# Graph attention over eight batches: residual, head statistics, scaling and gamma per half batch of 2048 elements, not per head of 512

## The diff under test

Six operations of VectorE that ran once for each head on 128x512 run once for each half batch on 128x2048: adding h, the head sums, centring, scaling, gamma, and, for the last half batch, adding x and beta. The squares and their sums run twice for each half batch, on 128x1024. The two tiny statistics steps of GpSimd take 32 values of each partition at once, not 8. `sq` holds half of a half batch, so the second squares wait for the first sums. The steps (n modulo 16) in which each one runs are new.

```diff
-        sq = sb("sq", [P, IT, E])
+        sq = sb("sq", [P, IT // 2, D])
...
-            def head_scale(k):
-                n = k * 2
-                pool.wait_ge(s2_made, k + 1)
-                pool.wait_ge(norm_made, k)
+            def head_scale(r):
+                n = r * 2
+                pool.wait_ge(s2_made, 2 * r + 2)
+                pool.wait_ge(norm_made, r)
...
-                if c == 1 and 0 <= k - 2 < U:
-                    head_mean(k - 2)
-                if c == 1 and 0 <= k - 3 < U:
-                    head_scale(k - 3)
+                if n % 16 == 5 and 21 <= n < NQ + 16:
+                    head_mean((n - 21) // 16)
+                if n % 16 == 9 and 25 <= n < NQ + 16:
+                    head_scale((n - 25) // 16)
...
-            def squares(k):
-                act.wait_ge(cent_made, k + 1)
-                act.wait_ge(s2_made, k)
-                act.activation(sq[:], att_of(k), ACT.Square).then_inc(sq_made, 1)
+            def squares(r, half):
+                act.wait_ge(cent_made, r + 1)
+                act.wait_ge(s2_made, 2 * r + half)
+                act.activation(sq[:], att[:, r % 2, half * 4:half * 4 + 4, :], ACT.Square).then_inc(sq_made, 1)
...
-                if c == 0 and 0 <= k - 3 < U:
-                    squares(k - 3)
+                if n % 16 in (7, 8) and 23 <= n < NQ + 10:
+                    squares((n - 23) // 16, n % 16 - 7)
...
-            def square_sums(k):
-                dve.wait_ge(sq_made, k + 1)
-                dve.wait_ge(r_step, 2 * k)
-                dve.reduce_sum(s_head[:, 1, :], sq[:], AX.X).then_inc(s2_made, 1)
-
-            def normalise(k):
-                dve.wait_ge(r_step, 2 * k + 2)
-                dve.tensor_tensor(att_of(k), att_of(k), over_e(r_head[:]), ALU.mult).then_inc(norm_made, 1)
+            def square_sums(r, half):
+                dve.wait_ge(sq_made, 2 * r + half + 1)
+                dve.wait_ge(r_step, 2 * r)
+                dve.reduce_sum(s_head[:, 1, half * 4 * H:(half + 1) * 4 * H],
+                               sq[:].rearrange("p t (h e) -> p (t h) e", h=H), AX.X).then_inc(s2_made, 1)
+
+            def normalise(r):
+                dve.wait_ge(r_step, 2 * r + 2)
+                dve.tensor_tensor(heads_of(r), heads_of(r), over_heads(r_head[:]), ALU.mult).then_inc(norm_made, 1)
...
-                if c == 1 and 0 <= k - 2 < U:
-                    add_h(k - 2)
-                if c == 2 and 0 <= k - 2 < U:
-                    centre(k - 2)
-                if c == 3 and 0 <= k - 3 < U:
-                    normalise(k - 3)
+                done = (n - 21) // 16
+                if n % 16 == 5 and 21 <= n < NQ + 16:
+                    add_h(done)
+                if n % 16 == 6 and 21 <= n < NQ + 16:
+                    centre(done)
+                if n % 16 == 11 and 21 <= n < NQ + 16:
+                    normalise(done)
                 if n < NQ:
                     keep_signs(n)
...
-                if c == 1 and 0 <= k - 2 < U:
-                    head_sums(k - 2)
-                if c == 1 and 0 <= k - 3 < U:
-                    square_sums(k - 3)
-                if c == 3 and 0 <= k - 3 < U:
-                    gain(k - 3)
-                if c == 3 and U - H <= k - 3 < U:
-                    add_last(k - 3)
+                if n % 16 == 5 and 21 <= n < NQ + 16:
+                    head_sums(done)
+                if n % 16 in (8, 9) and 21 <= n < NQ + 16:
+                    square_sums(done, n % 16 - 8)
+                if n % 16 == 11 and 21 <= n < NQ + 16:
+                    gain(done)
+                if n == NQ + 11:
+                    add_last(done)
                 if n < NQ:
                     other_signs(n)
```

More of the change, by code:

```diff
@@ L86, in main_path @@
         ln_scale = sb("ln_scale", [P, 1])
-        exponent = sb("exponent", [P, IT])
+        exponent = sb("exponent", [P, IT * H])
         xT = sb("xT", [P, 2, KD, 2 * P])
@@ L103, in main_path @@
         att = sb("att", [P, 2, IT, D])
-        sq = sb("sq", [P, IT, E])
+        sq = sb("sq", [P, IT // 2, D])
         scrap_h = sb("scrap_h", [P, 4 * D], BF16)
-        s_head = sb("s_head", [P, 2, IT])
-        m_head = sb("m_head", [P, IT])
-        r_head = sb("r_head", [P, IT])
+        s_head = sb("s_head", [P, 2, IT * H])
+        m_head = sb("m_head", [P, IT * H])
+        r_head = sb("r_head", [P, IT * H])
         bn_row = sb("bn_row", [P, IT, 6])
@@ L206, in over_t, with heads_of, over_heads @@
             return ap.unsqueeze(1).to_broadcast([P, IT, E])
+        def heads_of(r, t0=0, t1=IT):
+            return att[:, r % 2, t0:t1, :].rearrange("p t (h e) -> p (t h) e", h=H)
+        def over_heads(ap):
+            return ap.unsqueeze(2).to_broadcast([P, IT * H, E])
         def att_of(k):
@@ L319, in add_x @@
             def add_x(r):
-                pool.wait_ge(norm_step, 4 * r + 4)
+                pool.wait_ge(norm_step, r + 1)
                 pool.dma_start(att[:, r % 2, :, :], x_t[:, r, :, :], accum_op=ALU.add).then_inc(x_added[r % 2], 16)
@@ L333, in beta_last, with head_mean @@
                 pool.dma_start(xb, src, accum_op=ALU.add).then_inc(xb_made, 16)
-            def head_mean(k):
-                pool.wait_ge(s1_made, k + 1)
-                pool.wait_ge(cent_made, k)
+            def head_mean(r):
+                pool.wait_ge(s1_made, r + 1)
+                pool.wait_ge(cent_made, r)
                 pool.tensor_scalar(m_head[:], s_head[:, 0, :], -1.0 / E, 0.0, ALU.mult, ALU.add).then_inc(mean_made, 1)
-            def head_scale(k):
-                n = k * 2
-                pool.wait_ge(s2_made, k + 1)
-                pool.wait_ge(norm_made, k)
+            def head_scale(r):
+                n = r * 2
+                pool.wait_ge(s2_made, 2 * r + 2)
+                pool.wait_ge(norm_made, r)
                 pool.tensor_scalar(s_head[:, 1, :], s_head[:, 1, :], 1.0 / E, EPS_HEAD, ALU.mult, ALU.add)\
@@ L354, in row_scale @@
                 pool.wait_ge(r2_made, n + 1)
-                pool.tensor_tensor(r_row[:], v_row[:], exponent[:], ALU.pow).then_inc(r2_made, 1)
+                pool.tensor_tensor(r_row[:], v_row[:], exponent[:, 0:IT], ALU.pow).then_inc(r2_made, 1)
             for c in range(4):
@@ L390, in copy_h @@
                     act.wait_ge(hb_made, (b - 1) * 8)
-                    act.wait_ge(o_made, (b - 2) * UB + (H if m < IT else UB))
+                    act.wait_ge(o_made, (b - 2) * 2 + (1 if m < IT else 2))
                     act.wait_ge(lc_made, (b - 1) * 2)
@@ L562, in attend @@
                                          op0=ALU.max, op1=ALU.mult).then_inc(att_made, 1)
[L564 to L573, removed]
@@ L575, in centre @@
-            def centre(k):
-                dve.wait_ge(mean_made, k + 1)
-                dve.tensor_tensor(att_of(k), att_of(k), over_e(m_head[:]), ALU.add).then_inc(cent_made, 1)
-            def square_sums(k):
-                dve.wait_ge(sq_made, k + 1)
-                dve.wait_ge(r_step, 2 * k)
-                dve.reduce_sum(s_head[:, 1, :], sq[:], AX.X).then_inc(s2_made, 1)
-            def normalise(k):
-                dve.wait_ge(r_step, 2 * k + 2)
-                dve.tensor_tensor(att_of(k), att_of(k), over_e(r_head[:]), ALU.mult).then_inc(norm_made, 1)
@@ L588, in gain, with add_h @@
[L588 to L594, removed]
+            def add_h(r):
+                b, q = r // 2, r % 2
+                dve.wait_ge(att_made, 4 * r + 4)
+                dve.tensor_tensor(att[:, q, :, :], att[:, q, :, :], hs[:, b % 2, q * IT:(q + 1) * IT, 0:D], ALU.add)\
+                    .then_inc(o_made, 1)
@@ new lines, in head_sums, with centre @@
+            def head_sums(r):
+                dve.wait_ge(o_made, r + 1)
+                dve.wait_ge(mean_made, r)
+                dve.reduce_sum(s_head[:, 0, :], heads_of(r), AX.X).then_inc(s1_made, 1)
+            def centre(r):
+                dve.wait_ge(mean_made, r + 1)
+                dve.tensor_tensor(heads_of(r), heads_of(r), over_heads(m_head[:]), ALU.add).then_inc(cent_made, 1)
+            def square_sums(r, half):
[3 more added lines that the diff above has]
+                               sq[:].rearrange("p t (h e) -> p (t h) e", h=H), AX.X).then_inc(s2_made, 1)
@@ new lines, in normalise, with gain, add_last @@
+            def normalise(r):
+                dve.wait_ge(r_step, 2 * r + 2)
+                dve.tensor_tensor(heads_of(r), heads_of(r), over_heads(r_head[:]), ALU.mult).then_inc(norm_made, 1)
+            def gain(r):
+                dve.wait_ge(norm_made, r + 1)
+                gamma = gamma_bc[:].unsqueeze(1).to_broadcast([P, IT, D])
+                dve.tensor_tensor(att[:, r % 2, :, :], att[:, r % 2, :, :], gamma, ALU.mult).then_inc(norm_step, 1)
+            def add_last(r):
+                dve.wait_ge(norm_step, r + 1)
@@ L595, in add_last @@
                 dve.wait_ge(xb_made, 16)
```

(10 more changed lines are left out.)

## The program it belongs to

```python
h = jnp.einsum('bnd,hde->bhne', x, W)
e_src = jnp.einsum('bhne,hte->bhtn', h, a_src)
e_dst = jnp.einsum('bhne,hte->bhtn', h, a_dst)
...                                   # weight = mask * (e_src + e_dst)
weight = jax.nn.leaky_relu(weight, negative_slope=0.01)
weight = jnp.where(node_adj[:, None] == 0, NEG, weight)
attention = jax.nn.softmax(weight, axis=-1)
dst = jnp.einsum('bhij,bhje->bhie', attention, h) + bias[None, :, None, :]
out = jax.nn.relu(dst) + h
mu = out.mean(axis=-1, keepdims=True)
var = out.var(axis=-1, keepdims=True)
out = (out - mu) / jnp.sqrt(var + EPS) * ln_gamma[None, :, None, :] + ln_beta[None, :, None, :]
# heads side by side, then
return _layernorm(x + out, axis=-1)
```

## The kernel as it stood

| | |
|---|---|
| time, median of 3 (range) | 1456.01 us (1447.11 to 1465.63) |
| profiled execution: time / span | 1458.26 us / 1456.5 us |
| PE busy | 1231.1 us (85%) |
| VectorE (DVE) busy | 1343.0 us (92%), 2155 instructions |
| ScalarE (ACT) busy | 1252.1 us (86%) |
| GpSimd (POOL) busy | 478.7 us (33%) |
| granted TensorE clock, mean | 0.95 |
| chain that ended last | PE 52%, DVE 20%, issue 14%, ACT 8% |

### Profiler output for the unedited kernel

How to read it: one execution, slowest core, us unless ns; L and a number is a source line. 1 busy time by engine, 2 the same in 40 slices (tenths; PEclk the granted TensorE clock), 3 DMA queues, 4 the chain that set the end, 5 groups by cost and what they waited for, 6 DMA issues and landing times.

```text
span 1456.5 us, 73059 instructions
## 1 busy us (share of the span) xinstructions
PE 1231.1 (85%) x33312; PEld 1188.1 (82%) x33312; DVE 1343.0 (92%) x2155; ACT 1252.1 (86%) x1393; POOL 478.7 (33%) x325
## 2 busy tenths in 40 slices
PE   5699969989799897999889896998869899887980
PEld 4699969988698897989878886988868899887980
DVE  2698999999999999999999999999998989999986
ACT  2999998999799996999979998799968989888940
POOL 1003233432333432243243334244231342334332
PEclk9799989999899998999999999999999999989995
DMA  9634275574648554575736637566554755537151
GB/s 152 106 75 81 49 105 98 101 144 68 84 105 131 106 95 64 97 127 97 119 76 111 113 78 103 105 107 126 76 79 97 121 95 79 87 75 133 47 89 59
DMA packets 112274, 140.51 MB, mean 96 GB/s; under 512 B 5264, under 2 KB 102672, under 8 KB 111952
## 3 DMA queue, kind: packets, MB, share of 16 engines
q0 software_dynamic: 66032, 66.07, 40.6%
q1 hardware_dynamic: 44960, 67.84, 14.2%
q10 hardware_dynamic: 960, 1.70, 0.4%
HBM read 219.09 MB, written 17.17 MB: 162 GB/s over the span
## 4 chain that ended last, share of the span: by engine, by line
PE 52%; DVE 20%; issue 14%; ACT 8%; DMA 3%; POOL 2%; DVEq 0%; SPq 0%; ACTq 0%; POOLq 0%
PE acc L753 45%; ACT s L427 7%; PE hp L735 6%; DVE gn L515 4%; DVE gn L510 4%; POOL s_head L344 1%; DMA att<-scratch_beta 1%; DVE vh L649 1%; DVE v L642 1%; DVE met_adj L523 1%; DVE s_head L582 1%; DVE att L656 1%; POOL r_head L347 1%; DVE bn_row L627 1%; DVE att L568 1%
## 5 line engine op out<-in xcount | busy, mean ns | idle before, releaser
L753 PEld LDWEIGHTS acc<-vh,gn 128*128 128x128 fp8e4 x32768 | 1100.5, 99 | 205.0 <-issue 186.8
L753 PE MATMUL acc<-vh,gn 128*128 128x65 f16 x32768 | 1116.3, 196 | 174.9 <-issue 142.5
L427 ACT ACTIVATE s<-sbc,lc 128x1024 int8<-128x1024 f32 x1024 | 1084.7, 1144 | 26.6 <-DVE gn L510 20.5
L510 DVE TENSOR_TENSOR gn<-s,m 128x2048 uint16<-128x2048 uint16 x256 | 311.3, 1216 | 5.1 <-ACT s L427 4.2
L515 DVE TENSOR_TENSOR gn<-gn,m 128x2048 uint16<-128x2048 uint16 x256 | 312.3, 1220 | 2.4
L338 POOL TENSOR_SCALAR m_head<-s_head 128x8 f32<-128x8 f32 x64 | 13.3, 208 | 824.2 <-DVE s_head L573 824.2
L344 POOL TENSOR_SCALAR s_head<-s_head 128x8 f32<-128x8 f32 x64 | 173.3, 2708 | 27.2 <-DVE s_head L582 27.2
L347 POOL TENSOR_TENSOR r_head<-s_head,exponent 128x8 f32<-128x8 f32 x64 | 144.1, 2252 | 5.3
L735 PE MATMUL hp<-wa,xT 128*128 128x264 f32 x448 | 128.2, 408 | 4.8 <-issue 2.6
L393 ACT ACTIVATE hs<-hp 128x264 f32<-128x264 f32 x128 | 49.4, 386 | 86.5 <-PE hp L735 85.9
L649 DVE TENSOR_TENSOR vh<-v,vh 128x520 f16<-128x520 f32 x128 | 83.5, 693 | 27.0 <-ACT vh L436 27.0
(11 more groups left out here) (56 smaller groups left out, 590.2 us busy)
## 6 DMA issues: line engine op xcount, KB each, us to landing
m<-in_adjT POOLq DMA_DIRECT2D x64, 512.0 KB, 13.0
sbc<-scratch_rows SPq DMA_DIRECT2D x64, 512.0 KB, 5.3
out<-att SPq DMA_DIRECT2D x16, 1024.0 KB, 5.4
att<-in_x POOLq DMA_DIRECT2D x15, 1024.0 KB, 10.2
att<-scratch_beta POOLq DMA_DIRECT2D x15, 1024.0 KB, 9.8
xT<-in_xT SPq DMA_DIRECT2D x56, 256.0 KB, 3.4
gn<-in_xT ACTq DMA_DIRECT2D x3, 512.0 KB, 5.7
m<-in_x SPq DMA_DIRECT2D x1, 1024.0 KB, 7.9
```

The lines of the kernel that those rows point to most:

```text
L427: ins = act.activation(s8[:, n % S_SLOTS, j, :], sbc[:, k % SBC_SLOTS, :], ACT.Sign, bias=nd, scale=-1.0)
L510: dve.tensor_tensor(u16(gn[:, n % GN_SLOTS, 0, :, :]), u16(s8[:, n % S_SLOTS, :, :]), u16(mask_of(n)), ALU.bitwise_and).then_inc(and_made, 1)
L753: ins = pe.matmul(out[:, f * E1:(f + 1) * E1], mask, vh[:, h, j, f, part, :], start=(j == 0 and it % 3 == 0 and f == 0 and part == 0), sto ...
```

## Forecast, written ahead of the run

VectorE was taken to bound the kernel. 1456 - 39 (saving) + 65 (handshake) + 17 (power) + 12 (end) = 1511 us, lowered to 1503 us for idle falling together; range 1465 to 1540 us.

## On the chip

Change in run time: +3.7%.

The changed kernel takes 1510.1 us in the median of four executions (1509.35 to 1511.95); the kernel before takes 1456.18 us in the median of four. The ratio to the kernel before is 1.0371, with a 95% interval of 1.0305 to 1.0438: 3.7% slower.

A forecast was written before the change was run, and what follows sets the result against it.

The forecast's parts named there:

- idle that falls together: Whole kernel: some added idle coincides with waits already there, so the forecast is 1503 us, not the sum of 1511.
- the handshake: Step 8: second squares wait for VectorE's first sums, delaying step 9's signs; about 4.5 us idle times 15, plus 65 us.
- VectorE sets the pace: Whole kernel: VectorE is busy 1343 of 1456.5 us, so time added or saved in its stream moves the end.
- The saving of 39 us: VectorE's merged operations: 17 fewer instructions at 0.14 us save 2.4 us a half batch, 39 us in all.
- The power's plus of 17 us: GpSimd's power on 32 values takes 6 to 9 us; VectorE's wait grows from 17.7 to about 35 us.
- The end: Last half batch, nothing beside it: its chain takes about 26 us where the last head took 13, plus 12 us.
- The other side: Step 8 lag absorbed by TensorE's four buffers, power cost unchanged: about 1422 us; chance of over 2% faster 0.11.

## Afterwards

### Why the prediction was right in direction and total, and in which terms it was not

The forecast was 1503 us with a range of 1465 to 1540 us, from terms that add up to 1511 us, less 8 us for idle that falls together. Measured were 1510.1 us, against 1456.18 us before.

**The main cause is the handshake that the half-sized buffer of squares makes between ScalarE and VectorE.** The prediction named it: ScalarE may start the second squares only after VectorE has summed the first, in step 8, and the signs of step 9 come behind them. It expected some 4.5 us of idle VectorE in each of 15 half batches, 65 us. The timelines show 66.1 us there, against 6.7 us before: 59.4 us more. Two runs show it as a cause. The kernel before, with nothing changed but a wait of ScalarE for VectorE at this place, took 1509.22 us. That it comes so near to the changed kernel's 1510.1 us is in part chance: it idles 51.4 us in step 8 and 14.1 us more than before at the DMA that adds beta. And with GpSimd's power (the inverse root) cut in two parts of 16 values, so that it hardly holds anything up, the kernel took 1506.72 us with one small buffer of squares and 1459.86 us with a second one: the handshake costs 46.9 us. That is less than its idle time, since without it VectorE idles 22.0 us more in steps 1 to 4 of 16, most of it for signs and for TensorE's buffers. It does not take a lower TensorE clock: the mean granted clock fell from 0.95 to 0.932 in the changed kernel, but the kernel before with the wait alone is as slow at 0.945.

**VectorE sets the pace.** Right: in the kernel before it was idle for 113.5 us of 1456.5 and almost never waited for TensorE, and 63.2 us more of idle time with 10.0 us less work made the span 53.2 us longer.

**The saving of 39 us was mis-sized; it is 10.0 us.** The prediction priced each instruction saved at 0.14 us, from the durations of single instructions of two kinds (411 ns for a statistics instruction on 256 elements, 686 ns for a multiplication on 512). In durations it was nearly right: added up over the whole trace they fell by 37.5 us (1498.2 to 1460.7). But an instruction that does not wait starts before the recorded end of the one ahead, and this overlap fell too, by 27.5 us (155.2 to 127.7); what is left is 10.0 us. In the end of the kernel before, one of 512 elements begins 0.60 us after the one ahead of it:

```profile
1412.03 0.69 DVE L573 TENSOR_REDUCE s_head<-att 128x8 f32<-128x512 f32 x1
1412.63 0.68 DVE L582 TENSOR_REDUCE s_head<-sq 128x8 f32<-128x512 f32 x1
```

In the changed kernel one of 2048 elements takes 2.20 us from start to start:

```profile
722.58 1.22 DVE L516 TENSOR_TENSOR gn<-s,m 128x2048 uint16<-128x2048 uint16 x1
723.72 2.29 DVE L598 TENSOR_TENSOR att<-att,gamma_bc 128x2048 f32<-128x2048 f32 x1
725.92 1.22 DVE L521 TENSOR_TENSOR gn<-gn,m 128x2048 uint16<-128x2048 uint16 x1
```

So a merged operation saves 4 x 0.60 - 2.20 = 0.20 us, not 0.43, and all of them about 1.2 us a half batch, some 19 us. Part of that was given back where a small operation had stood between VectorE's two mask operations, `keep_signs` and `other_signs`, of which the second needs the result of the first: with an operation between them, as above, the next instruction begins 1.14 us after `keep_signs`; with none it is 1.25 us, and VectorE loses 0.1 us in five more steps of 16:

```profile
740.77 1.22 DVE L516 TENSOR_TENSOR gn<-s,m 128x2048 uint16<-128x2048 uint16 x1
742.02 1.23 DVE L521 TENSOR_TENSOR gn<-gn,m 128x2048 uint16<-128x2048 uint16 x1
```

This split fits the 10.0 us (19 - 16 x 5 x 0.11 = 10), but no run isolates it. The Trainium skill, VectorE: DVE Perf Modes, The DRAIN you can't avoid, says that the next operation does not start until the pipeline is empty, and that one which is not held starts earlier. The trace agrees with the second part: the next one starts 0.08 us before the recorded end where there is no dependence, and 0.03 us after it where there is one.

**The power's plus of 17 us was wrong for the changed kernel: VectorE's wait for it fell by 3.3 us.** The prediction let VectorE's wait for the power grow from 17.7 to about 35 us. That the power's length grows with the number of values was right: 6.3 us for 32 values against 2.36 for 8, and 5.43 against 1.64 undisturbed. But the wait was 14.4 us, not 35. The step that failed is the sum of two delays as if they were independent. With the handshake taken away alone, by a second buffer of squares, the wait for the power rose to 45.4 us and the kernel gained only 15 us (1495.15); with the power cut in two as well it was at 1459.86. So the power costs 35.3 us without the handshake and 3.4 us beside it (1510.1 against 1506.72), and the two, which are 46.9 and 35.3 us when each is alone, cost 50.2 us together. The 35.3 and the 3.4 us compare different sessions, between which the kernel before moved by up to 5.5 us; by the ratios to before they are 28 us and nothing (1.0244 against 1.0053, 1.0371 against 1.0381).

The two idle times do not lie over each other: the handshake's comes ahead of the second sum, the power's behind it. What differs most is GpSimd's small scaling ahead of the power. It took 1.11 to 1.13 us in all half batches of the changed kernel but the last; with the handshake gone it took 4.60 us in seven of 16 and 2.85 us in six. From the second sum to the end of the power this is 33 us more in all, and VectorE's wait for the power grew by 31.0 us. In the seven half batches VectorE stands idle 0.50 us for ScalarE's high values during this stretch of the changed kernel, and goes on without a pause when the handshake is gone; the scaling then ends 0.07 us behind the first VectorE instruction that is followed by a pause. Why it is already over at 1.11 us in the changed kernel is left open. The Trainium skill, GPSIMD Engine Reference, Key points, says that GpSimd shares its SBUF interfaces with VectorE and contends with VectorE's instructions with two SBUF inputs; the trace agrees in that the same operation takes 0.22 us in the last half batch, where VectorE is idle.

**The end: 12 us predicted, 14.1 us measured.** The prediction gave the last half batch, which runs alone, 12 us more. From the last `weigh` (the first step of taking a head out of PSUM) to the end of the span the kernel before takes 35.8 us (1456.5 - 1420.7) and the changed one 49.9 us (1509.7 - 1459.8). Its serial part in the changed kernel:

```profile
1476.60 0.22 POOL L350 TENSOR_SCALAR s_head<-s_head 128x32 f32<-128x32 f32 x1 [7.15 <-DVE s_head L588]
1476.90 5.43 POOL L353 TENSOR_TENSOR r_head<-s_head,exponent 128x32 f32<-128x32 f32 x1
1482.37 2.29 DVE L593 TENSOR_TENSOR att<-att,r_head 128x2048 f32<-128x2048 f32 x1 [5.85 <-POOL r_head L353]
1484.70 2.29 DVE L598 TENSOR_TENSOR att<-att,gamma_bc 128x2048 f32<-128x2048 f32 x1
```

**The total was luck in part.** The sum of 1511 us lay close to the measured 1510.1 because mis-sized terms cancelled: 29 us too much saving against 20 us too much for the power and 6 us for the handshake. The measured terms (-10.0, +59.4, -3.3, +14.1) add up to 60.2 us, where the span grew by 53.2 us; the prediction had no term for VectorE's wait for the DMA that adds beta, which fell by 10.4 us.

**The other side**, 1422 us if TensorE's stock of buffers took the lag up, was ruled out by the kernel before with the wait alone: the stock of four took up little of it, and the time rose by 3.4%. Even with a second buffer of squares and the power in two parts the change gains nothing (ratio 1.0053). In the profile of that kernel the last `weigh` comes at 1412.3 us, 8.4 us earlier than before, and 48.3 us follow it, 12.5 us more than before: what is saved in the body is lost again where the last half batch runs alone. That the merged operations of 2.3 us starve TensorE was tested by doing two of them, the residual and the head sums, head by head again in that kernel: 1458.47 against 1459.86 us, no difference beyond the spread.

### What to carry to other kernels

Before merging operations across a pipeline, list who waits for whom inside one step: a scratch buffer that becomes too small for the merged piece adds a round trip between two engines, and where both are busy most of the time (86% and 92% here), that can cost more than the saved instructions bring: 46.9 us against 10.0 us here. Price an instruction saved by start-to-start times of neighbours in the trace, not by its duration. And when two waits follow each other on one path, measure with both, either and neither: removing one alone showed 15 of the 50 us here. A wait taken away can also give back less than its idle time, 46.9 of 66 us here, because other waits grow.

### What the hardware showed that was not expected

- GpSimd's power goes up with its values per partition: 1.64 us for 8 and 5.43 us for 32 undisturbed, so about 0.16 us a value, and 6.3 us beside a busy VectorE.
- A scaling of 32 values on GpSimd took 0.22 us with VectorE idle, and 1.11, 2.85 or 4.60 us beside it. On 8 values, in the kernel before, it took 0.20 to 5.20 us: what VectorE did beside it mattered, and not the number of values.
- Taking away a wait of one engine made an operation of another slower (that scaling, 1.11 to 2.85 us in the median), though the scaling itself was not changed.
- Instructions of VectorE that follow each other without a wait overlap by 0.08 us in the trace. In the kernel before the overlaps add up to 155.2 us, so durations add up to 1498.2 us and busy time to 1343.0 us.
